# A recommendation tower in five unequal rounds instead of eight equal ones, its first layer in two steps through one PSUM bank

**Profile.** One profiled execution on the slowest core, in us unless ns is written; L12 is line 12 of the kernel. 1 busy time (PEld: TensorE's weight loads), 2 busy tenths in 40 slices (PEclk: granted clock), 3 DMA queues, 4 the chain that ended last, 5 costly groups with the idle time before them and its releaser, 6 DMA issues.

```text
span 786.4 us, 7725 instructions
## 1 busy us (share of the span) xinstructions
PE 731.8 (93%) x2480; PEld 449.0 (57%) x2480; DVE 692.0 (88%) x515; ACT 379.1 (48%) x538; POOL 498.5 (63%) x420
## 2 busy tenths in 40 slices
PE   0677899799999999999999999999999999999996
PEld 0224465456666666656666666656666666656654
DVE  1227897899999999999999999999999999999893
ACT  1004454455454565555445555455445555455452
POOL 6764578488667766777667766677667776423230
PEclk9978999899999999999999999999999999999999
DMA  4678479888877777887778777887777877875500
GB/s 122 155 176 194 126 173 230 203 188 192 201 185 191 189 183 181 210 206 178 179 172 195 188 188 172 211 209 191 169 179 183 189 189 173 205 200 128 121 0 0
DMA packets 101835, 136.18 MB, mean 173 GB/s; under 512 B 73147, under 2 KB 79726, under 8 KB 89860
## 3 DMA queue, kind: packets, MB, share of 16 engines
q1 hardware_dynamic: 91252, 131.75, 68.6%
q0 software_dynamic: 10240, 2.64, 3.5%
q10 hardware_dynamic: 304, 1.31, 0.7%
HBM read 127.46 MB, written 8.20 MB: 173 GB/s over the span
## 4 chain that ended last, share of the span: by engine, by line
PE 83%; DMA 5%; DVE 4%; POOL 3%; issue 2%; SPq 1%; ACT 1%; ACTq 0%; DVEq 0%; POOLq 0%
PE cur L525 19%; PE cur L505 14%; PE cur L532 12%; PE cur L533 12%; PE cur L508 10%; PE cur L539 8%; PE cur L515 4%; DMA near<-x_dram 3%; POOL emb L176 3%; PE mlp_ps L553 2%; DVE zr L450 2%; PE mlp_ps L561 2%; DMA emb<-table,ids_sb 1%; DVE zs L445 1%; DVE z_lo L458 1%
## 5 line engine op out<-in xcount | busy, mean ns | idle before, releaser
L176 POOL DMA_INDIRECT emb<-table,ids_sb x320 | 304.7, 952 | 88.3 <-issue 77.7
L185 POOL TENSOR_TENSOR z_plo<-zr,z_hi 128x1024 fp32r<-128x1024 f32 (+1 forms) x96 | 193.6, 2016 | 182.6 <-ACT z_hi L318 152.7
L313 ACT ACTIVATE z_hi<-zs 128x1024 fp32r<-128x1024 f32 (+1 forms) x128 | 145.2, 1135 | 283.9 <-DVE zs L445 283.9
L532 PE MATMUL cur<-z_hi,w_hi 128*128 128x512 f32 x448 | 229.7, 513 | 0.0
L450 DVE TENSOR_TENSOR zr<-feat_rep,factor 128x1536 f32<-128x1536 f32 (+1 forms) x128 | 206.1, 1610 | 0.0
L525 PE MATMUL cur<-zr,w_sb 128*128 128x512 f32 x384 | 187.6, 597 | 9.2 <-DVE zr L450 9.2
L458 DVE TENSOR_TENSOR z_lo<-zs,z_hi 128x1024 fp32r<-128x1024 f32 (+1 forms) x128 | 172.3, 1346 | 13.6 <-PE cur L539 8.6
L445 DVE TENSOR_TENSOR zs<-feat_rep,factor 128x1024 f32<-128x1024 f32 (+1 forms) x128 | 173.3, 1354 | 8.3 <-ACT factor L338 4.7
L533 PE MATMUL cur<-z_hi,w_lo 128*128 128x512 f32 x448 | 177.9, 397 | 0.0
L505 PE MATMUL cur<-z,w_sb 117*128 117x512 f32 x256 | 124.1, 630 | 15.3 <-DVE z L431 15.3
L532 PEld LDWEIGHTS cur<-z_hi,w_hi 128*128 128x128 f32 x448 | 85.0, 190 | 46.2 <-issue 26.0
(11 more groups left out here) (30 smaller groups left out, 322.2 us busy)
## 6 DMA issues: line engine op xcount, KB each, us to landing
feat_rep<-x_dram SPq DMA_DIRECT2D x32, 1280.0 KB, 8.7
hid_rep<-h_dram SPq DMA_DIRECT2D x31, 1024.0 KB
near<-x_dram SPq DMA_DIRECT2D x32, 936.0 KB
own<-x_dram SPq DMA_DIRECT2D x32, 234.0 KB
hop<-x_dram SPq DMA_DIRECT2D x32, 234.0 KB
emb<-table,ids_sb POOLq DMA_INDIRECT x320, 6.1
h_dram<-act SPq DMA_DIRECT2D x30, 128.0 KB, 4.0
x_dram<-emb SPq DMA_DIRECT2D x32, 80.0 KB
```

The source lines that it names most:

```text
L176: nc.gpsimd.indirect_dma_start(emb[q][:, g, :], None, table, bass.IndirectOffsetOnAxis(ids_sb[:, k:k + 1], 0)).then_inc(gathered[q], 16)
L185: nc.gpsimd.tensor_tensor(z_plo[k % PLO_BUFS][:, 0:POOL_LO[t], :], zr[n % ZR_BUFS][:, 0:POOL_LO[t], :], z_hi[n % HI_BUFS][:, DVE_LO[t]:SPL ...
L313: nc.scalar.activation(z_hi[n % HI_BUFS][:, 0:DVE_LO[t], :], zs[:, 0:DVE_LO[t], :], ACT.Copy).then_inc(hi_made, 1)
L532: nc.tensor.matmul(cur1[:], w1_hi[:, S_AT[t] + s, :], z_hi[n % HI_BUFS][:, s, :], start=False, stop=False)
```

**Timings so far.**

- Median of 3 runs: 790.36 us (789.97 to 794.01)
- Profiled execution: 788.23 us, span 786.4 us
- TensorE matmul (PE) busy: 731.8 us, 93% of the span
- VectorE (DVE) busy: 692.0 us, 88%
- ScalarE (ACT) busy: 379.1 us, 48%
- GpSimd (POOL) busy: 498.5 us, 63%
- Mean granted TensorE clock: 0.98
- Chain that ended last: PE 83%, DMA 5%, DVE 4%

**Task.**

```python
e = jnp.stack([tbl_0[ids[:, 0]], ...], axis=1)              # (1024, 39, 16)
z0 = jnp.einsum('bid,bjd->bdij', x0, x0).reshape(B, D, F0 * F0)
cur0 = relu(jnp.einsum('bdk,kl->bld', z0, W0))              # 128 rows
next_h, direct0 = jnp.split(cur0, 2, axis=1)                # 64 and 64
z1 = jnp.einsum('bid,bjd->bdij', x0, next_h).reshape(B, D, F0 * Fk)
cur1 = relu(jnp.einsum('bdk,kl->bld', z1, W1))
z = jnp.sum(jnp.concatenate([direct0, cur1], axis=1), axis=-1)
h = jnp.concatenate([z, dense_ctx], axis=1)                 # 208
h = jnp.maximum(h @ W_top1 + b_top1, 0.0)                   # 512
h = jnp.maximum(h @ W_top2 + b_top2, 0.0)                   # 256
y = h @ W_top3                                              # 1
```

**Modification.** The tower's rounds become 8, 8, 8, 6 and 2 units, 256, 256, 256, 192 and 64 columns. The tower's PSUM tile stays one bank of 512 columns; two groups of 256 columns fill it, so the four groups of layer 1 go through it in two steps, with ScalarE emptying the bank between them. A round's four steps (first layer in two, second, third) stand in the four units after the first that follows the round (units 9 to 12, 17 to 20, 25 to 28). The round of 6 begins ahead of unit 31, and its other three steps stand between the four steps of that unit's layer 1. The round of 2 runs behind unit 31.

```diff
-RU = 4
-ROUNDS = UNITS // RU
-RS = RU * S
+ROUND_UNITS = (8, 8, 8, 6, 2)
+ROUNDS = len(ROUND_UNITS)
+ROUND_END = [sum(ROUND_UNITS[:r + 1]) for r in range(ROUNDS)]
+RS = [n * S for n in ROUND_UNITS]
+RSMAX = max(RS)
...
+PHASE = {ROUND_END[r] + 1 + k: (k, r) for r in range(ROUNDS - 1) for k in range(4)}
...
-        mlp_ps = ps("mlp_ps", [P, M1, RS])
+        mlp_ps = ps("mlp_ps", [P, U])
...
+        def mlp_out(r, m):
+            return mlp_ps[:, m * RS[r]:(m + 1) * RS[r]]
...
# ScalarE
-            def mlp1(r):
-                act.wait_ge(mlp_mm, 3 * r + 1)
-                for m in range(M1):
-                    nc.scalar.activation(h1[:, m, :], mlp_ps[:, m, :], ACT.Relu, bias=bt1_sb[:, m:m + 1]).then_inc(mlp_act, 1)
+            def mlp1(r, part):
+                act.wait_ge(mlp_mm, 4 * r + part + 1)
+                for m in range(2 * part, 2 * part + 2):
+                    nc.scalar.activation(h1[:, m, 0:RS[r]], mlp_out(r, m % 2), ACT.Relu, bias=bt1_sb[:, m:m + 1]).then_inc(mlp_act, 1)
...
+            def tower(k, r):
+                if k < 2:
+                    act.wait_ge(mlp_in, 16 * 8)
+                    mlp1(r, k)
+                elif k == 2:
+                    mlp2(r)
+                else:
+                    mlp3(r)
...
                 if u + 2 < UNITS:
                     relu0(u + 2)
-                r, q = u // RU - 1, u % RU
-                if r >= 0 and q == 1:
-                    act.wait_ge(mlp_in, 16 * 8)
-                    mlp1(r)
-                elif r >= 0 and q == 2:
-                    mlp2(r)
-                elif r >= 0 and q == 3:
-                    mlp3(r)
+                if u in PHASE:
+                    tower(*PHASE[u])
                 round_hi(u, 2)
                 round_phi(u, 2)
+                if u == UNITS - 1:
+                    tower(1, ROUNDS - 2)
                 round_hi(u, 3)
+                if u == UNITS - 1:
+                    tower(2, ROUNDS - 2)
+                    tower(3, ROUNDS - 2)
...
             relu1(UNITS - 1)
-            mlp1(ROUNDS - 1)
-            mlp2(ROUNDS - 1)
-            mlp3(ROUNDS - 1)
+            for k in range(4):
+                tower(k, ROUNDS - 1)
...
# TensorE, at the end of each step t of layer1(u)
+                    if u == UNITS - 1 and t < TJ - 1:
+                        tower(t + 1, ROUNDS - 2)
...
+            def mlp1(r, part):
                 pe.wait_ge(mlp_in, 16 * 8)
-                pe.wait_ge(sum0_done, RU * r + RU)
-                pe.wait_ge(sum1_done, RU * r + RU)
-                if r:
-                    pe.wait_ge(mlp_act, GROUPS * r)
-                for m in range(M1):
...
+                pe.wait_ge(sum0_done, ROUND_END[r])
+                pe.wait_ge(sum1_done, ROUND_END[r])
+                if r or part:
+                    pe.wait_ge(mlp_act, GROUPS * r + 2 * part)
+                for m in range(2 * part, 2 * part + 2):
+                    for half, src in enumerate((top0, top1)):
+                        last = nc.tensor.matmul(mlp_out(r, m % 2), wt1_sb[0:src.shape[0], half, m * P:(m + 1) * P],
+                                                src[:, batch(r)], start=half == 0, stop=half == 1)
                 last.then_inc(mlp_mm, 1)
...
             for u in range(UNITS):
-                r, q = u // RU - 1, u % RU
...
+                if u in PHASE:
+                    tower(*PHASE[u])
                 if 0 < u < UNITS - 2:
                     layer0(u + 2)
                 layer1(u)
-            mlp1(ROUNDS - 1)
-            mlp2(ROUNDS - 1)
-            mlp3(ROUNDS - 1)
+            for k in range(4):
+                tower(k, ROUNDS - 1)
```

More of the change, by code:

```diff
@@ L108, in tower @@
         top1 = sb("top1", [P, BATCH])
-        h1 = sb("h1", [P, M1, RS])
-        h2 = sb("h2", [P, M2, RS])
+        h1 = sb("h1", [P, M1, RSMAX])
+        h2 = sb("h2", [P, M2, RSMAX])
         w0_back = z0[:, :, 0:WIDE]
@@ L165, in pooled_to, with batch @@
             return sum(m % TJ in POOLED for m in range(n + 1))
+        def batch(r):
+            return slice((ROUND_END[r] - ROUND_UNITS[r]) * S, ROUND_END[r] * S)
+        def mlp_out(r, m):
+            return mlp_ps[:, m * RS[r]:(m + 1) * RS[r]]
         block = ctx.enter_context(nc.Block())
@@ L341, in move @@
                 move_factor(FACTOR_AT[f])
-            def mlp1(r):
-                act.wait_ge(mlp_mm, 3 * r + 1)
-                for m in range(M1):
-                    nc.scalar.activation(h1[:, m, :], mlp_ps[:, m, :], ACT.Relu, bias=bt1_sb[:, m:m + 1]).then_inc(mlp_act, 1)
+            def mlp1(r, part):
+                act.wait_ge(mlp_mm, 4 * r + part + 1)
+                for m in range(2 * part, 2 * part + 2):
+                    nc.scalar.activation(h1[:, m, 0:RS[r]], mlp_out(r, m % 2), ACT.Relu, bias=bt1_sb[:, m:m + 1]).then_inc(mlp_act, 1)
             def mlp2(r):
-                act.wait_ge(mlp_mm, 3 * r + 2)
+                act.wait_ge(mlp_mm, 4 * r + 3)
                 for m in range(M2):
-                    nc.scalar.activation(h2[:, m, :], mlp_ps[:, m, :], ACT.Relu, bias=bt2_sb[:, m:m + 1]).then_inc(mlp_act, 1)
+                    nc.scalar.activation(h2[:, m, 0:RS[r]], mlp_out(r, m), ACT.Relu, bias=bt2_sb[:, m:m + 1]).then_inc(mlp_act, 1)
             def mlp3(r):
-                act.wait_ge(mlp_mm, 3 * r + 3)
-                nc.scalar.activation(y_sb[:, r * RS:(r + 1) * RS], mlp_ps[0:1, M2, :], ACT.Copy).then_inc(mlp_act, 1)
+                act.wait_ge(mlp_mm, 4 * r + 4)
+                nc.scalar.activation(y_sb[:, batch(r)], mlp_out(r, 0)[0:1, :], ACT.Copy).then_inc(mlp_act, 1)
+            def tower(k, r):
[6 more added lines that the diff above has]
+                    mlp3(r)
             def store_hidden(u):
@@ L543, in layer1 @@
                         layer0(2)
-            def mlp1(r):
+                    if u == UNITS - 1 and t < TJ - 1:
+                        tower(t + 1, ROUNDS - 2)
+            def mlp1(r, part):
                 pe.wait_ge(mlp_in, 16 * 8)
-                pe.wait_ge(sum0_done, RU * r + RU)
-                pe.wait_ge(sum1_done, RU * r + RU)
-                if r:
-                    pe.wait_ge(mlp_act, GROUPS * r)
-                for m in range(M1):
-                    for part, src in enumerate((top0, top1)):
-                        last = nc.tensor.matmul(mlp_ps[:, m, :], wt1_sb[0:src.shape[0], part, m * P:(m + 1) * P],
-                                                src[:, r * RS:(r + 1) * RS], start=part == 0, stop=part == 1)
+                pe.wait_ge(sum0_done, ROUND_END[r])
[6 more added lines that the diff above has]
+                                                src[:, batch(r)], start=half == 0, stop=half == 1)
                 last.then_inc(mlp_mm, 1)
@@ L560, in mlp2 @@
                     for k in range(M1):
-                        last = nc.tensor.matmul(mlp_ps[:, m, :], wt2_sb[:, k, m * P:(m + 1) * P], h1[:, k, :],
+                        last = nc.tensor.matmul(mlp_out(r, m), wt2_sb[:, k, m * P:(m + 1) * P], h1[:, k, 0:RS[r]],
                                                 start=k == 0, stop=k == M1 - 1)
@@ L567, in mlp3, with tower @@
                 for k in range(M2):
-                    last = nc.tensor.matmul(mlp_ps[0:1, M2, :], wt3_sb[:, k:k + 1], h2[:, k, :],
+                    last = nc.tensor.matmul(mlp_out(r, 0)[0:1, :], wt3_sb[:, k:k + 1], h2[:, k, 0:RS[r]],
                                             start=k == 0, stop=k == M2 - 1)
                 last.then_inc(mlp_mm, 1)
+            def tower(k, r):
+                if k < 2:
+                    mlp1(r, k)
+                elif k == 2:
+                    mlp2(r)
+                else:
+                    mlp3(r)
             pe.wait_ge(w0_folded, 1)
@@ L574, in _ @@
             for _ in range(8):
-                nc.tensor.matmul(mlp_ps[:].rearrange("p m n -> p (m n)"), w0_sb[:, 0, :], w0_sb[:, 0:U // WIDE, :], start=True, stop=True)
+                nc.tensor.matmul(mlp_ps[:], w0_sb[:, 0, :], w0_sb[:, 0:U // WIDE, :], start=True, stop=True)
             layer0(0)
```

**Effect.** The kernel now needs 1.3% more time.

The kernel with the change takes 802.08 us (median of 6 runs, 799.60 to 803.93) against 791.71 us for the kernel before on the same chips: a ratio of 1.0131, 95% interval 1.0105 to 1.0156. It is slower by 1.3%, where 794.0 us had been forecast with 797.5 us as the upper end.

What follows compares the result with a forecast made beforehand. TensorE was taken to bound the kernel in its middle, with VectorE leading near the end. The terms -0.5 - 1.8 + 6.4 - 1.6 + 1.0 gave +3.5 us, about 794.0 us, range 790.0 to 797.5.

Steps and rivals of the forecast that it cites:

- the tail: Behind unit 31: half the columns save about 2.3 us, one more hand-over to ScalarE costs 0.7, together -1.6 us.
- the middle: Before the end: fewer matmuls save perhaps 0.5 us; TensorE outrunning VectorE in units without tower work adds 1.0, a guess.
- unit 31: Second half-layer waits for ScalarE's late evictions: next weight step 3.6 us late, end of the unit 6.4 us late.
- units 29 and 30: Tower step in unit 29 goes away: -1.8 us; the one before unit 30: 0, as TensorE would wait for VectorE.
- another outcome: Whole kernel about 786.5 us if unit 31's wait for ScalarE is absorbed, leaving only savings; faster was given 0.10.

**Why the prediction was wrong.**

The direction was right (a slight loss), the size was not: +3.5 us was forecast and +10.4 measured. The main cause of the loss is the end of the kernel, where the change puts a round of six units into unit 31 and a round of two behind it. With this part alone, and the rounds of four kept before it, the kernel took 800.87 us, a ratio of 1.0104 to the kernel before; with the three large rounds alone it took 795.00 us, a ratio of 1.0026. Four terms of the forecast were too favourable: the tail by 3.25 us, the middle by 1.79, unit 31 by 1.41 and units 29 and 30 by 0.50, together the 6.95 us by which the loss exceeded the forecast. The length of a unit is here the time from VectorE's sum of the unit before to its own, and the tail is what follows the sum of unit 31.

**Unit 31: the mechanism was right, the half clock was missing.** The forecast was that the second half of the first layer waits for ScalarE, whose evictions of the first half stand late in its program, that the next weight step comes 3.6 us late by it, and that the rest of the round brings the end of the unit to 6.4 us late. The unit took 7.81 us more (20.46 against 12.65). With the end of the change alone the wait was 3.17 us and the clock stayed at 1.00: there the weight step came 3.69 us late and the unit took 18.80 us, 6.15 more. The remaining 1.66 us came with a granted clock of 0.50 for 2.7 us behind the wait, which the forecast did not have. In two other executions the clock stayed at 1.00 behind the same wait, one of them of a kernel with the same program up to the tail, whose unit 31 took 18.82 us. How often it falls there is not known.

The forecast also named another outcome, 786.5 us, for the case that the evictions come earlier and the wait is absorbed. With ScalarE's evictions moved ahead in unit 31 the second half of the first layer did not wait, and the unit took 15.41 us, 5.05 less; but the kernel took 796.06 us, a ratio of 1.0055 to the kernel before. The tower's own work kept the unit 2.76 us longer than before, and the tail and the middle gave no savings.

**The tail: the failed step.** The forecast let time go with the columns: half the columns were to save about 2.3 us, one more hand-over to ScalarE was to cost 0.7, and so the tail was to gain 1.6 us. It lost 1.65 us, and this is the largest miss. The fp32 matmuls of 64 columns stand 0.22 us apart at full clock, and so do those of 128 columns in the kernel before, so halving the columns saves almost nothing. The weight loads come at this pace too: in the tail of the kernel before, 16 of them, two to a matmul, took 1.86 us together, 0.116 us each. The Trainium skill bears on this, "TensorE: Matmul & The Clock Gate", section "LDWEIGHTS (loading the stationary operand)": a weight load takes its number of columns over 1.2 GHz, which for 128 columns is an estimated 107 ns. By it two weight loads per fp32 matmul would set an estimated floor of 0.21 us however few columns move; the measured 0.22 us agrees; at half clock, where these matmuls stood 0.43 us apart, the estimate does not describe them. That the weight loads are what sets the distance is an argument; no run here loaded fewer of them. Moreover the granted clock fell to half in the tail, so that the eight matmuls of the second layer took 3.55 us. In one execution with matmuls whose result nobody reads put into TensorE's waits the clock stayed at 1.00, the same layer took 2.00 us and the tail 9.45 us, against 9.56 us before the change. So the clock cost 1.76 us there, and what the shorter round gains at full clock, 0.1 us, is left of the 1.6 forecast. The tail without such matmuls was profiled in three kernels, and in each the clock fell before the second layer was done; where it fell earlier the tail took longer, 12.14 us with the evictions in unit 31 moved and 12.45 us with the end of the change alone.

**The middle: right in kind, guessed too low.** A saving of 0.5 us by fewer matmuls and a loss of 1.0 us where TensorE outruns VectorE gave +0.5; it was +2.29 us over units 5 to 28. Both kernels with rounds of four took 529.43 and 529.44 us there, all with large rounds 531.68 to 531.72. In the units without tower work one sum follows the other after 21.48 us, with VectorE busy for 21.90 of 22.00 us and TensorE for 21.78: VectorE sets the pace there. TensorE waits there for VectorE's products of layer 0, 0.22 us in seven units, 1.5 us in all; with rounds of four, where only one unit in four has no tower work, it never waits between 195 and 724 us. So these waits are two thirds of the 2.29 us. Where the rest goes is not shown, and no run took VectorE's load away.

**Units 29 and 30: nearly right.** Two tower steps leave this stretch, ahead of layer 1 of unit 29 and of unit 30. The forecast gave 1.8 us for the first and nothing for the second, where TensorE would only wait for VectorE. Together they gave 1.30 us, all of it between the sums of units 28 and 29; unit 30 took 18.31 and 18.32 us. TensorE does wait where the second step stood, 0.78 us for ScalarE to empty layer 1's bank, and 0.84 us for VectorE one step later. What either step gave by itself is not shown.

**What to carry to other kernels.**

Before tail work is cut into narrower matmuls, read from the trace how far apart matmuls of that width really stand: if the distance no longer falls with the columns, fewer columns save nothing, and a thinly used engine may lose its clock on top. When a step is interleaved into another engine's saturated stretch, look at the consumer's program order: here a place for the first evictions about 4.5 us earlier in the unit, in idle time of ScalarE, took 6 us off the changed kernel's median (802.08 to 796.06) and 5.05 us off the unit in the profiled executions, 1.66 of which went with the clock. Spread tower work evenly over the units where two engines are almost equally full; collected into bursts, it leaves units between them in which the other engine sets the pace.

**What the runs showed of the hardware.**

- At full clock an fp32 matmul with a new 128x128 weight took 0.22 us at 64 and at 128 columns, 0.325 us at 192 and 0.435 us at 256 (first-layer steps of four matmuls in 1.74 us).
- At half clock matmuls of 64 columns slowed down by almost the same factor as wide ones: 0.43 us apart against 0.22, and 0.64 against 0.325 at 192 columns.
- The granted clock fell to 0.50 in the tail without any wait of more than 1.61 us; the engine had been busy for 2.17 of the 5.2 us from 788.3 to 793.5 us. In the tail of the kernel before, with waits of 1.61, 1.23 and 0.72 us, it stayed at 1.00. The Trainium skill, in "TensorE: Matmul & The Clock Gate", section "What's actually happening", says that the gate passes four or eight of every eight pulses depending on how busy the engine has been; the levels 0.50 and 1.00 in these traces agree.
